# Tokenise on short columns, value products straight from the weights, and projection parts moved into the last head

## The chip, the cores and the metric

The kernel runs on the eight cores of one Trainium2 chip, one batch row on each core, with no exchange between them. The time is that of the slowest core, in microseconds of the device.

## The reference

An audio tower. The first two parts are what the change touches; seven more (an expert-choice feed-forward, a selective scan, a top-2 feed-forward, full attention, a wave feed-forward, window attention, another top-2 feed-forward) follow, each on a layer norm of `h` and added to it.

```
x: 8 x 375 x 64;  kernel: 9 x 64 x 128
wsq   = sum over 9 frames and 64 channels of x*x          # 367 frames
wnorm = sqrt(max(wsq, 0))
scale = 1 if wnorm < 1 else 1 / (wnorm + 1e-7)
v     = conv(x, kernel) * scale                           # 367 x 128
v_norm = max(abs(v), 1e-7)
h     = relu(tanh(v_norm * lam) * (v / v_norm) + bias)

q, k, v = layernorm(h) @ wq.T + bq, ... wk ..., ... wv ...   # 8 heads of 32
ph    = phazor / |phazor| * exp(-|phazor|)                # complex, per head 32 x 32
state[t] = sum over s <= t of init * ph**(t-s) * k[s,i] v[s,j]  +  last * ph**(t+1)
out[t,j] = sum over i of q[t,i] * real(state[t])[i,j]
h     = h + out @ wout.T + bias
```

## The kernel before

A core keeps its 367 frames in columns and the 128 channels in partitions. The work is written as blocks, one queue of instructions for each engine in written order, with semaphores between them; nothing reorders it.

**Tokenise.** ACT squares x, PE sums the channels with a matrix of ones onto all 128 partitions, and DVE adds neighbours at distances 1, 2 and 4 and then a ninth frame (L344, L345). ACT takes the root, DVE adds epsilon and inverts it (L358, L359); PE has meanwhile made the convolution in five products (L279) and goes through 23 filling products of `keep_clock` (L386), whose result nobody reads. DVE makes v, its magnitude, the two clips of v/eps (L365, L366), ACT the tanh (L305), DVE the product and ACT bias and ReLU into `hidden` (L308). Then LayerNorm: a centring product (L403), squares, a variance as one column for each chunk of 128 frames (L408), and three products that spread it back (L415). POOL builds tables of powers of the phazor in `levels` (L132 to L141), the carries (L177 to L180, the turn over a whole span) and the products of the odd frames; the same with the start values makes `phz_drive`, the factors for the inputs.

**Phazor.** A head's 1024 pairs lie as eight tiles of 128 lanes; time goes in eight spans of 46 frames, two frames a block. So there are 64 steps, n = 0 to 63, head h = n // 8 and span c = n % 8. For a head PE lays k and q on lanes (`fill_k` L553, `fill_q` L562) and the eight tiles of v (`fill_v` L575); before, v is made once for four heads (`fill_rows`, L612, read by DVE with its bias at L976) and a selector matrix `head_pick` spreads the head's rows over the lanes. DVE multiplies v by k into u (L917). In each step POOL multiplies u with the drive table (`drive`, L800), PE adds blocks (L587), DVE carries the last state in (L943), scans (L920) and turns it back (L934), PE adds the parts (L603), DVE multiplies with q into z (L959), and PE sums rows of z (L645). ACT makes odd products and drive products for coming heads tile by tile (L166, L196). What a block of two frames leaves out, its own and its preceding input, is the near work: products of q and k on POOL (L824, L825) with weights from `near_factors` and `near_weights`, PE's `sum_same` and `sum_last` (L619), DVE's products with v (L967, L972), and four near projections (L697, L699) in front of the two projections of `head_out` (L703). DVE adds their sum to `hidden` (L1007).

## Time and profile before

| | |
|---|---|
| median of 3 runs | 645.83 us (645.61 to 682.92) |
| the profiled execution | 644.29 us |
| span of its slowest core, core 0 | 642.5 us, mean granted clock 0.877 |
| span of its fastest core, core 3 | 630.5 us, mean granted clock 0.925 |
| busy on core 0 | PE 539.5, DVE 464.4, ACT 305.5, POOL 261.9 us |

The busy shares are means over nine parts with different limits. Tokenise and the phazor attention take the first 243 us of core 0, and only their rows tell about the change. A row of the timeline gives the start in the span, the time that the group took, the engine, line, operation and tiles, and in brackets how long the engine had been idle before and what ended that. The granted clock is the share of TensorE's full clock.

### The profile page before, as it was taken

What the parts mean: (1) busy time and instruction counts of PE and PEld (TensorE: products, weight loads), DVE (VectorE), ACT (ScalarE), POOL (GpSimd) and SP (SyncE); (2) the same over time, 40 slices, a digit from 0 to 9 for tenths busy, and PEclk for the clock granted to TensorE, in tenths of its full rate; (3) what the DMA queues carried; (4) which work ended last, traced back from release to release, by engine and by line L of the source; (5) the groups of instructions that cost most, each with busy time, mean ns of one, the idle gap of its engine ahead of it and who ended that gap; (6) DMA issues with size and microseconds to landing.
All of it is one profiled execution on the core that took longest, in us unless ns stands there. A gap on an engine that the chain in (4) does not pass through costs nothing. (4 is left out here: it accounts for less than half of the span.)

```text
span 642.5 us, 11310 instructions; the slowest of 8 cores (630.5 to 642.5 us)
## 1 busy us (share of the span) xinstructions
PE 539.5 (84%) x4178; PEld 317.8 (49%) x4178; DVE 464.4 (72%) x889; ACT 305.5 (48%) x712; POOL 261.9 (41%) x291
## 2 busy tenths in 40 slices
PE   6878889899899779994688889999898477789993
PEld 4534444444444446561243437778644211257783
DVE  6558999999999974646999993578562899723211
ACT  4460865644650005237465550533225599965540
POOL 4987899988875622005666650111200000000000
PEclk9799999999999999886688888899969755599997
DMA  6002100010010005800000000000070000000000
GB/s 149 13 1 84 64 14 14 3 24 3 1 25 2 2 2 163 257 1 1 0 1 1 1 1 1 0 2 2 2 244 20 0 1 1 1 1 1 0 1 12
DMA packets 10872, 17.86 MB, mean 28 GB/s; under 512 B 4321, under 2 KB 9410, under 8 KB 10050
## 3 DMA queue, kind: packets, MB, share of 16 engines
q1 hardware_dynamic: 10818, 17.15, 9.2%
q8 instruction: 33, 0.54, 0.3%
q14 instruction: 21, 0.17, 0.1%
HBM read 15.45 MB, written 0.19 MB: 24 GB/s over the span
## 5 line engine op out<-in xcount | busy, mean ns | idle before, releaser
L800 POOL TENSOR_TENSOR phz_driven<-phz_u,phz_drive 128x736 f32<-128x736 f32 x64 | 103.4, 1620 | 22.4 <-PE ps L587 19.9
L603 PE MATMUL ps<-phz_back,ident 64*64 64x184 f32 x1024 | 54.3, 326 | 15.6 <-DVE phz_z L959 15.2
L920 DVE TENSOR_TENSOR_SCAN ps<-phz_decays,ps 128x400 f32<-128x400 f32 x64 | 63.7, 995 | 2.7 <-DVE ps L943 0.2
L587 PE MATMUL ps<-phz_driven,ident 64*64 64x184 f32 x1024 | 57.3, 337 | 8.6 <-POOL phz_driven L800 6.3
L1361 POOL TENSOR_TENSOR ssm_h<-ssm_u,ssm_b_lane 128x734 f32<-128x734 f32 x31 | 50.6, 1633 | 26.1 <-ACT ssm_b_lane L1337 26.1
L934 DVE TENSOR_TENSOR phz_back<-ps,phz_turn 128x736 f32<-128x736 f32 x64 | 59.2, 924 | 2.2
L2030 PE MATMUL ps<-wave_wav,wave_pick 128*32 128x367 f32 x256 | 41.5, 796 | 19.5 <-ACT wave_wav L2056 19.5
L196 ACT ACTIVATE phz_prod<-phz_turn,phz_starts 128x46 f32<-128x46 f32 x224 | 51.9, 331 | 9.2 <-POOL phz_turn L133 9.2
L587 PEld LDWEIGHTS ps<-phz_driven,ident 64*64 64x64 f32 x1024 | 33.8, 132 | 43.7 <-issue 21.7
L1282 PE MATMUL ps<-ssm_hc,ident 128*128 128x367 f32 x128 | 54.5, 559 | 0.0
L1439 DVE TENSOR_TENSOR_SCAN ssm_h<-ps,ssm_h 128x734 f32<-128x734 f32 x32 | 53.6, 1679 | 0.8 <-POOL ssm_h L1361 0.8
L603 PEld LDWEIGHTS ps<-phz_back,ident 64*64 64x64 f32 x1024 | 36.3, 133 | 29.4 <-DVE phz_back L934 24.3
L1526 PEld LDWEIGHTS ps<-moe_w,moe_hid 128*128 128x128 f32 x384 | 46.2, 196 | 3.5 <-issue 0.6
L1526 PE MATMUL ps<-moe_w,moe_hid 128*128 128x128 f32 x384 | 46.2, 279 | 0.0
L1516 PE MATMUL ps<-normed,moe_w 128*128 128x367 f32 x128 | 44.2, 490 | 0.5 <-DVE normed L440 0.5
L1571 ACT ACTIVATE moe_hid<-ps,moe_b 128x367 f32<-128x367 f32 x64 | 33.6, 563 | 20.0 <-PE ps L1516 19.1
L575 PE MATMUL ps<-phz_v_rows,phz_lane_pick 32*128 32x367 f32 x96 | 42.2, 519 | 0.0
L2141 POOL MEMSET win_mask<- 128x256 f32 x1 | 0.3, 311 | 102.0 <-DVE hidden L2116 102.0
L917 DVE TENSOR_TENSOR phz_u<-ps,phz_k_rep 128x367 f32<-128x367 f32 x64 | 34.1, 532 | 5.1 <-PE ps L575 4.6
L386 PEld LDWEIGHTS ps<-centre,ident 128*128 128x128 f32 x240 | 33.8, 207 | 7.6 <-issue 5.5
L386 PE MATMUL ps<-centre,ident 128*128 128x128 f32 x240 | 37.5, 297 | 0.0
L2050 ACT ACTIVATE wave_wav<-wave_idx 128x2208 f32<-128x2208 int32 x16 | 32.5, 2028 | 3.9 <-DVE wave_idx L2105 3.9
(443 smaller groups left out, 994.8 us busy)
## 6 DMA issues: line engine op xcount, KB each, us to landing
moe_w<-in_moe_w SPq DMA_DIRECT2D x4, 2048.0 KB
moe_w<-in_moe_w SPq DMA_DIRECT2D x2, 1024.0 KB, 6.3
phz_drive<-phz_drive SPq DMA_DIRECT2D x16, 92.0 KB, 2.2
phz_wk<-in_wk_w SPq DMA_DIRECT2D x1, 512.0 KB
phz_wq<-in_wq_w SPq DMA_DIRECT2D x1, 512.0 KB
moe_gamma<-in_moe_gamma SPq DMA_DIRECT2D x1, 512.0 KB
moe_b<-in_moe_b SPq DMA_DIRECT2D x1, 512.0 KB
tok_w<-in_tok_kernel SPq DMA_DIRECT2D x1, 256.0 KB, 3.6
```

The source lines that it names most:

```text
L196: ins = self.nc.scalar.activation(self.in_block(self.prod[c], p)[:, :, tile, :], self.in_block(self.turn, p)[:, :, tile, :], ACT.Copy, sca ...
L386: nc.tensor.matmul(g.ps[:, SPARE_BANK, 0:DIM], g.ident[:, :], g.centre[:, :], start=True, stop=True)
L587: ins = nc.tensor.matmul(rows_of_blocks()[to * HALF:(to + 1) * HALF, x, :, :, TERMS:].rearrange("p a k c -> p k a c"), g.ident[rows, rows] ...
L603: ins = nc.tensor.matmul(out[to * HALF:(to + 1) * HALF, :].rearrange("p (a c) -> p a c", c=SPAN), g.ident[rows, rows], back[n % 2][rows, x ...
L800: nc.gpsimd.tensor_tensor(driven[n % 2][:, :, :, :], u[h % 2][:, :, c * SPAN:(c + 1) * SPAN].unsqueeze(1).broadcast_to(shape), g.drive_tab ...
L920: nc.vector.tensor_tensor_scan(g.ps[:, STATE_BANK, 0:2 * SCANNED], decays[n // SPANS % 2][:, :, :, :].rearrange("p t k c -> p (t k c)"), b ...
L934: tt(back[n % 2][:, :, :, :, :].rearrange("p x a k (m q) -> p (x a) k m q", q=STRIDE), blocks, turns, ALU.mult).then_inc(turned, 1)
L1282: ins = nc.tensor.matmul(g.ps[:, Y_BANKS[k], 0:FRAMES], g.ident[:, :], hc[st % RING][:, k, :], start=(st == 0), stop=(st == states - 1))
L1361: nc.gpsimd.tensor_tensor(h[st % 4][:, :, :], u[:, :, :], b_lane[st % RING][:, :].unsqueeze(1).broadcast_to([DIM, parts, FRAMES]), ALU.mul ...
L1439: nc.vector.tensor_tensor_scan(flat, d_a[st % sides], flat, 0.0, ALU.mult, ALU.add).then_inc(scanned, 1)
L1516: nc.tensor.matmul(g.ps[:, k, 0:FRAMES], w.w1[:, e, k * DIM:(k + 1) * DIM], x[:, 0:FRAMES], start=True, stop=True).then_inc(up_ready, 1)
L1526: ins = nc.tensor.matmul(out, hid[e % 2][:, k, c * DIM:(c + 1) * DIM], w.w2[:, e, k, :], start=(k == 0), stop=(k == inner - 1))
```

## The change

- **Norm of patches.** POOL adds the four window sums on 64 partitions. PE makes from them one column for each chunk (L286), ACT the root of 128x3, DVE epsilon and inverse of 128x3 (L379, L380). PE spreads it with three products (L297) between the third and the fourth product of the convolution, and ACT copies the spread scale out of PSUM.
- **Tanh beside the clips.** ACT makes magnitude and tanh while DVE clips; DVE takes the maximum with tanh(eps), the product, and then bias and ReLU (L393, L395). LayerNorm's root table is asked for before `hidden` is there.
- **Clock filling.** 16 filling products at the start, 14 after the convolution, where there were none and 23.
- **First head's values.** The value weights come first among the early transfers, with a semaphore of their own. DVE lays the first head's weights on lanes (`v_lanes`, L473, L477), and eight products make v from `normed` (L601), in four PSUM banks; the bias goes into u (L995). The row product follows the fourth tile, and ACT reads it. The second head has two banks.
- **First drives.** ACT makes eight of the drive products (L193) behind the norm, POOL three larger ones, and the drive sums come in halves, the half that crosses to other partitions first. Drive 0 is made in two halves (L915).
- **POOL's order.** Carries, odd sums, levels, near keys and the near factors move behind drives.
- **Last head.** The near sums of the second group come at spans 1 and 3 instead of 5 and 7; `project_near` with four near products and the first head group's projection stands in step 61; the last row sums are split at the last span; one projection remains behind them.

```diff
+            nc.gpsimd.memset(windows[:, FRAMES:], 1.0).then_inc(window_ready, 1)
+            pool.wait_ge(squared, 1)
+            summed = Steps(pool, window_step)
+            for i in range(3):
+                count = IN_LEN - 2 * 2 ** i + 1
+                summed(nc.gpsimd.tensor_tensor(sums[i + 1][:, 0:count], sums[i][:, 0:count], sums[i][:, 2 ** i:2 ** i + count],
+                                               ALU.add))
+            nc.gpsimd.tensor_tensor(windows[:, 0:FRAMES], sums[3][:, 0:FRAMES], sums[0][:, TAPS - 1:TAPS - 1 + FRAMES],
+                                    ALU.add).then_inc(window_ready, 1)
...
-            tables.carries()
...
+            keep_clock(nc, g, 16)
             pe.wait_ge(ones_ready, 1)
-            pe.wait_ge(squared, 1)
-            nc.tensor.matmul(g.ps[:, 0, 0:IN_LEN], g.ones[0:IN_CH, :], sq[:, :], start=True, stop=True).then_inc(sizes_ready, 1)
+            pe.wait_ge(window_ready, 2)
+            for c in range(CHUNKS):
+                ins = nc.tensor.matmul(g.ps[:, SIZE_BANK, c:c + 1], windows[:, c * DIM:(c + 1) * DIM], g.ones[0:IN_CH, 0:1],
+                                       start=True, stop=True)
+            ins.then_inc(sizes_ready, 1)

             pe.wait_ge(x_loaded, 16)
             pe.wait_ge(loaded, 48)
             for m in range(TAPS // 2 + 1):
                 k = DIM if m < TAPS // 2 else IN_CH
-                ins = nc.tensor.matmul(g.ps[:, 1, 0:FRAMES], w2[0:k, m, :], taps2[0:k, 2 * m:2 * m + FRAMES], start=(m == 0),
+                if m == TAPS // 2 - 1:
+                    pe.wait_ge(inverted, 1)
+                    for c in range(CHUNKS):
+                        ins = nc.tensor.matmul(g.ps[:, SCALE_BANK, c * DIM:(c + 1) * DIM],
+                                               size[:, c:c + 1].broadcast_to([DIM, DIM]), g.ident[:, :], start=True, stop=True)
+                    ins.then_inc(scale_spread, 1)
+                ins = nc.tensor.matmul(g.ps[:, CONV_BANK, 0:FRAMES], w2[0:k, m, :], taps2[0:k, 2 * m:2 * m + FRAMES], start=(m == 0),
                                        stop=(m == TAPS // 2))
             ins.then_inc(conv_ready, 1)
-            pe.wait_ge(cleared, 4)
-
-            keep_clock(nc, g, 23)
-
-            pe.wait_ge(y_ready, 2)
+
+            keep_clock(nc, g, 14)
+
+            pe.wait_ge(hidden_ready, 1)
...
-            nc.scalar.activation(scale[:, :], scale[:, :], ACT.Sqrt).then_inc(norm_ready, 1)
-            act.wait_ge(size_ready, 1)
+            act.wait_ge(sizes_ready, 1)
+            nc.scalar.activation(size[:, :], g.ps[:, SIZE_BANK, 0:CHUNKS], ACT.Sqrt).then_inc(norm_ready, 1)
+            nc.scalar.activation(th_eps[:, :], eps7[:, :], ACT.Tanh, scale=lam)
+            act.wait_ge(scale_spread, 1)
+            nc.scalar.copy(scale[:, :], g.ps[:, SCALE_BANK, 0:FRAMES]).then_inc(scale_copied, 1)
+            act.wait_ge(v_ready, 1)
+            nc.scalar.activation(vn[:, :], v[:, :], ACT.Abs).then_inc(abs_ready, 1)
...
+            TurnTables(nc, g, 0, slice(0, 1)).drive_products_by_tile(range(TILES), (0,), (0,)).then_inc(even_ready, 1)
...
-            done(nc.vector.tensor_scalar(scale[:, :], scale[:, :], eps, 1.0, ALU.add, ALU.max))
-            done(nc.vector.reciprocal(scale[:, :], scale[:, :]))
+            done(nc.vector.tensor_scalar(size[:, :], size[:, :], eps, 1.0, ALU.add, ALU.max))
+            nc.vector.reciprocal(size[:, :], size[:, :]).then_inc(inverted, 1)
+
+            dve.wait_ge(g.wv_loaded, 16)
+            lay_on_lanes(nc.vector.tensor_copy, g.v_lanes, g.wv[:, 0:WIDTH]).then_inc(g.values_laid, 1)
+
             dve.wait_ge(conv_ready, 1)
-            done(tt(v[:, :], g.ps[:, 1, 0:FRAMES], scale[:, :], ALU.mult))
-            done(stt(vn[:, :], v[:, :], -1.0, v[:, :], ALU.mult, ALU.max))
-            nc.vector.tensor_scalar(vn[:, :], vn[:, :], eps, None, ALU.max).then_inc(size_ready, 1)
-
-            done(nc.vector.tensor_scalar(v[:, :], v[:, :], 1.0 / eps, 1.0, ALU.mult, ALU.min))
-            done(nc.vector.tensor_scalar(v[:, :], v[:, :], -1.0, None, ALU.max))
+            dve.wait_ge(scale_copied, 1)
+            tt(v[:, :], g.ps[:, CONV_BANK, 0:FRAMES], scale[:, :], ALU.mult).then_inc(v_ready, 1)
+
+            dve.wait_ge(v_ready, 1)
+            done(nc.vector.tensor_scalar(cut[:, :], v[:, :], 1.0 / eps, 1.0, ALU.mult, ALU.min))
+            done(nc.vector.tensor_scalar(cut[:, :], cut[:, :], -1.0, None, ALU.max))
             dve.wait_ge(tanh_ready, 1)
-            tt(v[:, :], v[:, :], th[:, :], ALU.mult).then_inc(y_ready, 1)
+            done(stt(cut[:, :], th[:, :], th_eps[:, 0:1], cut[:, :], ALU.max, ALU.mult))
+            dve.wait_ge(params_loaded, 48)
+            nc.vector.tensor_scalar(g.hidden[:, :], cut[:, :], bias[:, 0:1], 0.0, ALU.add, ALU.max).then_inc(hidden_ready, 1)

             dve.wait_ge(cleared, 4)
             nc.vector.tensor_reduce(g.own_row[:, :], g.ident[:, :].rearrange("p (h j) -> p j h", j=WIDTH), AX_X, ALU.add)
-            for k in range(2):
-                lay_on_lanes(nc.vector.tensor_copy, g.head_pick[k], g.ident[:, k * WIDTH:(k + 1) * WIDTH])
+            lay_on_lanes(nc.vector.tensor_copy, g.head_pick, g.ident[:, WIDTH:2 * WIDTH])
...
-    FIRST_V_BANKS = (V_BANK, STATE_BANK)
+    FIRST_V_BANKS = (V_BANK, STATE_BANK, Z_BANK, CROSSED_BANK)
...
+                if h == 0:
+                    nc.tensor.matmul(g.ps[:, v_bank(n), 0:FRAMES], g.v_lanes[:, t, :], g.normed[:, 0:FRAMES],
+                                     start=True, stop=True).then_inc(v_filled, 1)
+                    return
...
+            def project_near():
+
+                pe.wait_ge(last_out, 2)
+                for group in range(2):
+                    nc.tensor.matmul(g.ps[:, KQ_BANK, 0:FRAMES], g.wout_rows[:, group, :], near_same[:, group, :],
+                                     start=(group == 0), stop=False)
+                    nc.tensor.matmul(g.ps[:, KQ_BANK, 1:FRAMES:STRIDE], g.wout_rows[:, group, :], near_last[:, group, :],
+                                     start=False, stop=False)
+                pe.wait_ge(out_copied, 1)
+                nc.tensor.matmul(g.ps[:, KQ_BANK, 0:FRAMES], g.wout[:, 0, :], head_out[:, 0, :], start=False, stop=False)
+
+            half, last_span = SPANS // 2 * SPAN, (SPANS - 1) * SPAN
...
-            fill_rows(0)
+            pe.wait_ge(g.wv_loaded, 16)
             fill_k(0)
+            pe.wait_ge(g.values_laid, 1)
             for n in range(TILES):
                 fill_v(n)
+                if n == 3:
+                    fill_rows(0)
...
+                if h == HEADS - 1:
+                    if c == 1:
+                        sum_same(1)
+                    if c == 3:
+                        sum_last(1)
+                    if c == 5:
+                        project_near()
...
-            sum_rows(HEADS - 1, by_column, slice(half, three_quarters))
-            sum_rows(HEADS - 1, by_column, slice(three_quarters, FRAMES))
-            pe.wait_ge(last_out, 2)
-            for group in range(2):
-                nc.tensor.matmul(g.ps[:, KQ_BANK, 0:FRAMES], g.wout_rows[:, group, :], near_same[:, group, :],
-                                 start=(group == 0), stop=False)
-                nc.tensor.matmul(g.ps[:, KQ_BANK, 1:FRAMES:STRIDE], g.wout_rows[:, group, :], near_last[:, group, :],
-                                 start=False, stop=False)
+            sum_rows(HEADS - 1, by_column, slice(half, last_span))
+            sum_rows(HEADS - 1, by_column, slice(last_span, FRAMES))
+            keep_clock(nc, g, IN_NORM)
             pe.wait_ge(out_copied, 2)
-            for group in range(2):
-                ins = nc.tensor.matmul(g.ps[:, KQ_BANK, 0:FRAMES], g.wout[:, group, :], head_out[:, group, :],
-                                       start=False, stop=(group == 1))
-            ins.then_inc(projected, 1)
+            nc.tensor.matmul(g.ps[:, KQ_BANK, 0:FRAMES], g.wout[:, 1, :], head_out[:, 1, :], start=False, stop=True
+                             ).then_inc(projected, 1)
             keep_clock(nc, g, AT_END)
...
+            def make_first_drives():
+
+                tables = TurnTables(nc, g, 0, slice(0, 1))
+                for c, p in ((1, 0), (0, 1), (1, 1)):
+                    ins = tables.drive_product(c, p)
+                done(ins)
+                pool.wait_ge(g.even_ready, 1)
+                tables.drive_sums(slice(1, 2)).then_inc(drives_ready, 1)
+                done(tables.drive_sums(slice(0, 1)))
+
+            def drive_first():
+
+                for x in range(2):
+                    if x:
+                        pool.wait_ge(crossed[0], 32)
+                    pool.wait_ge(u_done, TILES // 2 * (x + 1))
+                    shape = [DIM, 2, HALF_TILES, SPAN]
+                    tiles = slice(x * HALF_TILES, (x + 1) * HALF_TILES)
+                    ins = nc.gpsimd.tensor_tensor(
+                        driven[0][:, :, tiles, :], u[0][:, tiles, 0:SPAN].unsqueeze(1).broadcast_to(shape),
+                        g.drive_tab[0][:, 0, :, x, :, :], ALU.mult)
+                ins.then_inc(drive_done, 1)
...
-            make_drives(0, 0)
-            start_levels(1, 2)
-            make_odd(0)
+            make_first_drives()
             for n in range(steps):
                 h, c = divmod(n, SPANS)
                 pair, at = divmod(n, 2 * SPANS)
-                drive(h, c)
+                if n:
+                    drive(h, c)
+                else:
+                    drive_first()
+                    TurnTables(nc, g, 0).carries().then_inc(carries_ready, 1)
+                    make_odd(0)
 ...
+                if n == 1:
+                    start_levels(1, 2)
+                if n == 2:
+                    near_keys(0)
...
-                if n == 4:
-                    near_factors()
...
+                if n == 20:
+                    near_factors()
...
+                    dve.wait_ge(carries_ready, 1)
...
-            multiply_last_v(1)
+                if h == HEADS - 1 and c == 2:
+                    multiply_v(1)
+                if h == HEADS - 1 and c == 4:
+                    multiply_last_v(1)
```

Of PE's instructions from the start of the program to the first blocks, before (L386 is `keep_clock`, L612 `fill_rows`, L575 `fill_v`):

```order
L273 MATMUL ps<-tok_sq,ones 128x375
L279 MATMUL ps<-tok_taps,tok_w 128x367 x5
L386 MATMUL ps<-centre,ident 128x128 x23
L403 MATMUL ps<-hidden,centre 128x367
...
L612 MATMUL ps<-normed,phz_wv 128x367
L553 MATMUL ps<-normed,phz_wk 128x367
L575 MATMUL ps<-phz_v_rows,phz_head_pick 128x367 x8
L553 MATMUL ps<-normed,phz_wk 128x367
L562 MATMUL ps<-normed,phz_wq 128x367
L587 MATMUL ps<-phz_driven,ident 64x2x4x23 x8
```

The same stretch after (L412 is `keep_clock`, L601 the value products, L647 `fill_rows`):

```order
L412 MATMUL ps<-centre,ident 128x128 x16
L286 MATMUL ps<-ones,tok_windows 128x1 x3
L300 MATMUL ps<-tok_taps,tok_w 128x367 x3
L297 MATMUL ps<-ident,tok_size 128x128 x3
L300 MATMUL ps<-tok_taps,tok_w 128x367 x2
L412 MATMUL ps<-centre,ident 128x128 x14
L429 MATMUL ps<-hidden,centre 128x367
...
L581 MATMUL ps<-normed,phz_wk 128x367
L601 MATMUL ps<-normed,phz_v_lanes 128x367 x4
L647 MATMUL ps<-normed,phz_wv 128x367
L601 MATMUL ps<-normed,phz_v_lanes 128x367 x4
```

The convolution is cut by the spread, filling products stand at two places, and the row product went from the head of the values to their middle.

Of POOL's queue around drive 0 (L800), before:

```order
L132 TENSOR_TENSOR phz_drive<-phz_prod 128x2x184
L133 TENSOR_TENSOR phz_drive<-phz_prod 128x2x184
L136 COPY phz_turn<-phz_unit 128x32
L141 TENSOR_TENSOR phz_small<-phz_turn 128x32 x2
...
L141 TENSOR_TENSOR phz_small<-phz_turn 128x32x2 x2
L132 TENSOR_TENSOR phz_turn<-phz_small 128x16x2
L133 TENSOR_TENSOR phz_turn<-phz_small 128x16x2
L132 TENSOR_TENSOR phz_turn<-phz_prod 128x184
L133 TENSOR_TENSOR phz_turn<-phz_prod 128x184
L800 TENSOR_TENSOR phz_driven<-phz_u,phz_drive 128x736
```

And after (drive 0 is the pair at L915, drive 1 is L852):

```order
L915 TENSOR_TENSOR phz_driven<-phz_u,phz_drive 128x2x184 x2
L177 COPY phz_carry<-phz_turn 128x16
L178 COPY phz_carry<-phz_turn 128x16
L179 COPY phz_carry<-phz_turn 128x16
L180 TENSOR_SCALAR phz_carry<-phz_turn 128x16
L132 TENSOR_TENSOR phz_turn<-phz_prod 128x184
L133 TENSOR_TENSOR phz_turn<-phz_prod 128x184
L852 TENSOR_TENSOR phz_driven<-phz_u,phz_drive 128x736
L136 COPY phz_turn<-phz_unit 128x32
L141 TENSOR_TENSOR phz_small<-phz_turn 128x32 x2
```

Levels and odd sums stood ahead of the first drive; now carries and odd sums stand behind it, and the levels behind the second.

Of PE's queue at the end of the phazor stage, before (L697 to L703 are the projections):

```order
L645 MATMUL ps<-phz_z,phz_row_pick 32x91 x2
L645 MATMUL ps<-phz_z,phz_crossed_pick 32x91 x2
L697 MATMUL ps<-phz_near_same,phz_wout_rows 128x367
L699 MATMUL ps<-phz_near_last,phz_wout_rows 128x183
L697 MATMUL ps<-phz_near_same,phz_wout_rows 128x367
L699 MATMUL ps<-phz_near_last,phz_wout_rows 128x183
L703 MATMUL ps<-phz_head_out,phz_wout 128x367 x2
```

And after, from step 61 on (L622 adds blocks, L638 parts, L680 rows; L693 to L698 and L753 are the projections):

```order
L638 MATMUL ps<-phz_back,ident 64x184 x8
L693 MATMUL ps<-phz_near_same,phz_wout_rows 128x367
L695 MATMUL ps<-phz_near_last,phz_wout_rows 128x183
L693 MATMUL ps<-phz_near_same,phz_wout_rows 128x367
L695 MATMUL ps<-phz_near_last,phz_wout_rows 128x183
L698 MATMUL ps<-phz_head_out,phz_wout 128x367
L680 MATMUL ps<-phz_z,phz_row_pick 32x184 x2
L680 MATMUL ps<-phz_z,phz_crossed_pick 32x184 x2
L622 MATMUL ps<-phz_driven,ident 64x2x4x23 x8
...
L412 MATMUL ps<-centre,ident 128x128 x2
L753 MATMUL ps<-phz_head_out,phz_wout 128x367
```

Five of the six projections went from behind the last row sums to a place ahead of the last step's blocks.

## Rows read from the trace of the kernel before

**Rows 1.** The page's first line: span of the slowest core, range of cores.

```profile
span 642.5 us, 11310 instructions; the slowest of 8 cores (630.5 to 642.5 us)
```

**Rows 2.** Timeline, DVE on core 0, 8 to 22: start, us, group, idle before.

```profile
8.93 1.70 DVE L344 TENSOR_TENSOR tok_sums<-tok_sums 128x374 f32<-128x374 f32 x3
...
13.28 2.45 DVE L359 RECIPROCAL tok_scale<-tok_scale 128x367 f32<-128x367 f32 x1
15.76 0.54 DVE L361 TENSOR_TENSOR tok_v<-ps,tok_scale 128x367 f32<-128x367 f32 x1
...
17.40 0.80 DVE L365 TENSOR_SCALAR tok_v<-tok_v 128x367 f32<-128x367 f32 x1
...
18.92 0.67 DVE L368 TENSOR_TENSOR tok_v<-tok_v,tok_th 128x367 f32<-128x367 f32 x1
```

**Rows 3.** Timeline, ACT on core 0, 17 to 72.

```profile
17.51 0.51 ACT L305 ACTIVATE tok_th<-tok_vn 128x367 f32<-128x367 f32 x1 [4.45 <-DVE tok_vn L363]
...
20.24 1.28 ACT L423 ACT_TABLE_LOAD   x1
...
64.14 7.40 ACT L166 ACTIVATE phz_prod<-phz_turn,phz_next 128x46 f32<-128x46 f32 x32 [5.43 <-POOL phz_turn L133]
```

**Rows 4.** Timeline, PE on core 0, 6 to 36 (a product is two passes).

```profile
6.80 5.53 PE L279 MATMUL ps<-tok_taps,tok_w 128*128 128x367 f32 x10 [1.40 <-DMA tok_w<-in_tok_kernel]
12.26 5.40 PE L386 MATMUL ps<-centre,ident 128*128 128x128 f32 x46
20.27 0.89 PE L403 MATMUL ps<-hidden,centre 128*128 128x367 f32 x2 [2.61 <-ACT hidden L308]
...
26.58 1.53 PE L612 MATMUL ps<-normed,phz_wv 128*128 128x367 f32 x2
...
28.91 6.12 PE L575 MATMUL ps<-phz_v_rows,phz_head_pick 128*128 128x367 f32 x16 [0.18 <-DVE phz_v_rows L976]
```

**Rows 5.** Timeline, POOL on core 0, two of its drives.

```profile
35.68 1.60 POOL L800 TENSOR_TENSOR phz_driven<-phz_u,phz_drive 128x736 f32<-128x736 f32 x1 [0.89 <-DVE phz_u L917]
...
53.14 1.62 POOL L800 TENSOR_TENSOR phz_driven<-phz_u,phz_drive 128x736 f32<-128x736 f32 x1 [2.96 <-PE ps L587]
```

**Rows 6.** Timeline, PE on core 0, the end of the phazor stage.

```profile
239.84 0.89 PE L697 MATMUL ps<-phz_near_same,phz_wout_rows 128*128 128x367 f32 x2
...
241.80 1.40 PE L703 MATMUL ps<-phz_head_out,phz_wout 128*128 128x367 f32 x4
```

**Rows 7.** Timeline, POOL on core 0, the same pair at two times.

```profile
9.66 1.11 POOL L141 TENSOR_TENSOR phz_small<-phz_turn 128x32 f32<-128x32 f32 x2
...
29.65 0.50 POOL L141 TENSOR_TENSOR phz_small<-phz_turn 128x32 f32<-128x32 f32 x2
```

**Rows 8.** Windows, core 0: stretch, length, PE busy (instructions), granted clock, DMA share, GB/s.

```profile
22.00:23.00 1.00, 0.85 (x4) 0.50 0.00 0
28.00:29.00 1.00, 0.82 (x4) 1.00 0.00 0
```

**Rows 9.** Timeline, PE on core 3, first and last of LayerNorm.

```profile
18.69 0.88 PE L403 MATMUL ps<-hidden,centre 128*128 128x367 f32 x2 [1.22 <-ACT hidden L308]
...
23.52 0.88 PE L612 MATMUL ps<-normed,phz_wv 128*128 128x367 f32 x2 [0.18 <-DVE normed L440]
```

**Rows 10.** Windows, core 3, the same columns.

```profile
19.00:23.00 4.00, 3.44 (x25) 1.00 0.02 2
```

**Rows 11.** Windows, core 0, POOL busy in four stretches.

```profile
19.90:21.30 1.40, 1.36 (x5) 0.93 0.00 0
29.30:35.00 5.70, 3.62 (x12) 1.00 0.16 35
49.10:53.10 4.00, 1.00 (x4) 1.00 0.00 0
...
37.30:64.10 26.80, 22.58 (x29) 0.94 0.15 49
```

**Rows 12.** Timeline, DVE on core 0, its last near product.

```profile
238.53 0.35 DVE L972 TENSOR_TENSOR phz_near_last<-ps,phz_v_rows 128x183 f32<-128x183 f32 x1 [1.52 <-PE ps L619]
```

## What the change will do, told before it was run

> **What bounds the kernel now.** I read the page, then the cores, then the timeline of each engine in the 60 us that the change touches. The profiled execution took 644.29 us and its slowest core, core 0, spans 642.5, so 1.79 lie around it; the fastest, core 3, ended 12 us earlier [rows 1]. I work on core 0. Up to the first drive of POOL the kernel is a single file. DVE adds the window sums (three in 1.70, a fourth at their mean of 0.57), inverts 128x367 values in 2.45, forms v at 15.76, then goes through magnitude, clips and the tanh product alone; the first clip starts at 17.40, the product at 18.92 [rows 2]. ACT's tanh takes 0.51 and waits 4.45 for DVE, and only after the ReLU does it load the root table (20.24, 1.28), which stands in front of the norm's squares [rows 3]. PE begins LayerNorm at 20.27 after 2.61 idle and has `normed` in use at 26.58 [rows 4]. The first drive starts at 35.68, waiting for DVE's last u, and ends at 37.28 [rows 5]. From there POOL sets the pace through the first two heads, with waits between; then PE, DVE and ACT share each step. What ends the phazor stage is a run of projections on PE from 239.84 to 243.20 [rows 6].
>
> **Tokenise, sums and inverse.** Four sums leave DVE: 1.70 + 0.57 = 2.2 (rounded down for overlap). The inverse could start at 13.28 - 2.2 = 11.05 [rows 2]. They go to POOL, which is idle there, but POOL then works beside DVE's small operations. POOL's first 128x32 pair took 1.11 beside DVE's sums and a later one 0.50 [rows 7], so overlap costs something; I charge 0.5 of the 2.2. Two operations on 128x3 replace the 2.45: each is bounded by nothing and the 0.57 of a 367-column sum, and with three columns nearer to nothing: 0.2 each, 0.4. Inverse done: 11.05 + 0.5 + 0.4 = 11.95.
>
> The Trainium skill ("SBUF — State Buffer", section "Who interferes with whom") has a rule that speaks against this move: a VectorE instruction with two SBUF inputs and a GpSimd instruction that reads SBUF exclude each other for a whole instruction, whichever starts first. The 1.11 against 0.50 agrees in sign. With a charge for every sum instead of my 0.5 the time is that of the first rival.
>
> **Spread, convolution, v.** The column comes back over three products between the third and fourth product of the convolution. 46 passes of that shape took 5.40 [rows 4], so six take 0.7, with the way into PSUM 0.9: 12.85. Two convolution products follow. Before, ten passes took 5.53, 1.11 a product [rows 4], on a cold engine; after the 16 filling products I expect a warm one. A warm 367-column product lies between 0.61 (two in 1.40, the last 0.17 being taken as the drain) [rows 6] and 0.765 (eight in 6.12, where DVE also paced them) [rows 4]; I take 0.72 throughout. 12.85 + 1.44 + 0.17 = 14.45, and v, 0.54, ends at 15.0 against 16.30. ACT's copy of the scale runs under the two products. Gain 1.3; with cold products 0.5.
>
> **v to LayerNorm.** Before, 20.27 - 16.30 = 3.97. Now ACT makes magnitude and tanh (0.51 each, under the two clips) while DVE does the clips (18.92 - 17.40 = 1.52 together), then a joint maximum and product (0.67) [rows 2], then bias and ReLU in place of ACT's pass, about 0.65 as the clips' mean is. With the handover to PE that is 2.9, so LayerNorm starts at 17.9: 2.35 earlier in all. DVE loses one selector layout, which was hidden, and gains the lanes of the value weights before v: it waits there for the weights' DMA, now first in the early list. If that DMA were late, v would wait; until 14.45 it has cover.
>
> **LayerNorm.** On core 0 L403 to L612 took 26.58 - 20.27 = 6.31, and the granted clock there was 0.50 (the 1.2 GHz level), after 2.61 idle [rows 4, 8]. On core 3, with 1.22 idle, the clock stayed at 1.00 (2.4 GHz) and the same stretch took 23.52 - 18.69 = 4.83 [rows 9, 10]. After the change 14 filling products (28 passes, 3.3) stand from 14.45 to 17.75, so PE hardly idles: I take core 3's time, -1.48. The table load now precedes `hidden`: on core 0 the load ended 20.24 + 1.28 - 20.27 = 1.25 after L403 began, while the product is there after 0.89 [rows 3, 4]: 0.4. Values can start at 17.9 + 6.31 - 1.48 - 0.4 = 22.3, that is 4.25 earlier. ACT's eight even products (32 such took 7.40 [rows 3], so 1.9) come behind its last norm operation, beside the end of the norm on DVE and PE; if half stuck out, the read of k would be 0.9 later, which four banks of values cover.
>
> **First values to the first drive.** Before, 37.28 - 26.58 = 10.7. The row product and DVE's bias pass came first, and two banks made PE and DVE alternate. Now ten products run through four banks (one k, eight values, one row product): 10 x 0.72 + 0.17 = 7.37, then the last u 0.53, half a drive 0.84 and handovers 0.16: 8.9, so -1.8. POOL's drive sums, done at 29.3 before (where its levels begin), lose the carries and one product ahead of them and are done near 27.5, before the fifth u. At 0.61 a product 1.1 more is gained; at 0.765 0.4 less. The first drive ends 4.25 + 1.8 = 6.0 earlier, near 31.3.
>
> **What POOL gets instead.** Levels 1 and 2 and the odd sums were done before drive 0, under the values: 3.62 busy from 29.3 to 35.0. Carries were at 19.9, 1.36 [rows 11]. Both now come behind drive 0, and DVE's first `carry` waits for the carries. On POOL's queue that is +3.6 and about +1.2 of work. Against it stand its waits up to ACT's odd products at 64.14 (which waited 5.43 on POOL) [rows 3]: in 37.30 to 64.10 POOL was busy 22.58 of 26.80, and 2.96 of the rest is one wait in front of a drive [rows 5, 11]. These 3.8 (without 0.4 of seams between instructions) are filled. The near factors with their 1.0 busy before 53.1 [rows 11] go to steps 20 to 22, where they are late for nothing before head 3's near work. +3.6 + 1.2 - 3.8 - 1.0 = 0, with handovers +0.1. The price if the waits don't vanish is the second rival. A point at which DVE stands still is the wait for carries: behind it are its first scans; 1.2 after drive 0 is before the second step's blocks are added, so I charge nothing.
>
> **The end.** Four near products and one head product leave the last chain: 239.84 to 241.80 is 1.96 [rows 6], and the first of the two in 1.40 about 0.6, part of it under ACT's copy: -2.0. The wait of 1.52 for the last near sums also leaves DVE's queue in front of the last z [rows 12]. But the same five products, 1.96 + 0.6 = 2.6, now stand on PE in step 61, in front of the blocks that the last scan needs. No row gives PE's slack in that step, so from 0 to 2.6 of it is paid; the engines share the steps rather evenly there, so I take most, +1.9. Between -2.0 (all hidden) and +1.4 (all paid and the wait kept) I take -0.5.
>
> **Sum.** -6.0 + 0.1 - 0.5 = -6.4: 637.9 for a run like the profiled one. The median lies 1.54 above it: 645.83 - 6.4 = **639.4 us**. Cores 0, 1, 4 and 5 stay the last; a core that was warm in LayerNorm gains 1.5 less but was ahead.
>
> **Rivals.**
> - *Sums wait for each other* (0.12). Each of POOL's four sums and DVE's operation beside it exclude each other, at the 1.11 - 0.50 = 0.61 that the first pair shows. Then 2.4 instead of 0.5 is charged: +1.9, **641.3**. For it: that pair [rows 7]. Against it: DVE's sums beside that very pair took 0.57 each, as the product for v took (0.54) [rows 2].
> - *The moved POOL work finds no gaps* (0.12). POOL's waits came from PE and DVE, which keep their pace; then +3.8 comes back, **643.2**. For it: the 2.96 wait was released by PE, not by POOL. Against it: PE's blocks themselves follow POOL's drives two steps earlier, and the chain reaches ACT's odd products, which waited on POOL.
> - *Slower: PE stays at half clock* (0.05). If the gap between the spread and `hidden` drops the granted clock to 0.50 and it stays until the values are made, LayerNorm gives back 1.5, twelve products at 1.11 instead of 0.72 cost 4.7, two of the convolution 0.8: +7.0, **646.4**, slower than before. It decides from the point where the clock is 0.50 beyond the fourth value product. Against it: before, the clock was back at 1.00 by 28 [rows 8], and less idle time stands ahead.
> - *More than forecast* (0.16): products at 0.61 (-1.1), no charge on POOL's sums (-0.5), and the end wholly hidden (-1.5): **636.3**.
>
> **How the numbers follow.** The forecast has 0.55. 2% is about what one can tell from no change here: below 632.9 or above 658.7. None of the cases gets there but by a sum of errors: faster 0.03, same 0.96, slower 0.01. For the range, the forecast's own bounds (0.4 on the products, 0.5 on v, -1.5 and +1.9 at the end, 0.5 at POOL) give 637 to 642; the larger gain and the POOL rival reach 634.8 and 643.8, and the slower case is left out.
>
> **What would show it.** Right: LayerNorm's first product near 17.9 with a granted clock of 1.00 from there to 30; the first drive's second half ending near 31.3; POOL's 2.96 wait gone and ACT's 32-block odd products starting near 58; a single projection after the last row sums. Wrong: PE idle for over 2 us before LayerNorm, value products over 0.9 apart, a wait of DVE for the carries or of PE's last blocks behind the near projections, or heads 1 and 2 that end at the old time.

## The result, and the profile after

The changed kernel took 648.35 us (median; 647.42 to 681.7) against 645.09 of the kernel before, a ratio of 1.0051 with an interval of 1.003 to 1.0073. Forecast were 639.4 and a range of 634.8 to 643.8: wrong, and on the wrong side. Executions in which one die ended over 1% behind the other, or that took over 1.5% more than the fastest of their kernel, are left out of the ratios with an interval here and below, even where it was cores at a lower clock that held the die back; a ratio "of the medians" has all of them.

The table of the cores tells at once that not all of them got slower (columns: span, mean granted clock).

```profile
core 0: 636.1 us, clock 0.883
core 1: 634.1 us, clock 0.885
core 2: 644.8 us, clock 0.837
core 3: 645.1 us, clock 0.838
...
core 7: 646.1 us, clock 0.835
```

Cores 0 and 1 gained 6.4 and 7.0 (642.5 and 641.1 before). Cores 2 to 7 lost, at a lower clock; core 3, with 630.5, was the fastest before. So the first question is where cores 1 and 3 part. Up to the first drive they hardly do: its second half starts at 29.41 and 29.30. PE's timeline of core 1 answers to [rows 4, 9]:

```profile
16.84 0.89 PE L429 MATMUL ps<-hidden,centre 128*128 128x367 f32 x2
...
21.73 0.89 PE L581 MATMUL ps<-normed,phz_wk 128*128 128x367 f32 x2 [0.18 <-DVE normed L466]
22.45 2.63 PE L601 MATMUL ps<-normed,phz_v_lanes 128*128 128x367 f32 x8
24.91 0.78 PE L647 MATMUL ps<-normed,phz_wv 128*128 128x367 f32 x2
25.53 2.63 PE L601 MATMUL ps<-normed,phz_v_lanes 128*128 128x367 f32 x8
28.00 0.78 PE L581 MATMUL ps<-normed,phz_wk 128*128 128x367 f32 x2
```

And the same end of the values on core 3:

```profile
22.33 2.63 PE L601 MATMUL ps<-normed,phz_v_lanes 128*128 128x367 f32 x8
24.80 0.78 PE L647 MATMUL ps<-normed,phz_wv 128*128 128x367 f32 x2
25.41 2.83 PE L601 MATMUL ps<-normed,phz_v_lanes 128*128 128x367 f32 x8
28.07 0.93 PE L581 MATMUL ps<-normed,phz_wk 128*128 128x367 f32 x2
```

The second four value products take 2.63 on core 1 and 2.83 on core 3. The windows say why (stretch, length, PE busy, granted clock, DMA share, GB/s). Core 3:

```profile
26.00:27.00 1.00, 1.00 (x5) 1.00 0.04 8
27.00:28.00 1.00, 1.00 (x4) 0.82 0.38 88
...
60.00:160.00 100.00, 97.91 (x1094) 0.81 0.04 11
188.00:189.00 1.00, 1.00 (x28) 0.81 0.00 0
190.00:191.00 1.00, 0.98 (x17) 0.97 0.08 16
```

Core 1:

```profile
27.00:28.00 1.00, 1.00 (x5) 1.00 0.32 76
60.00:160.00 100.00, 90.19 (x1178) 1.00 0.04 9
```

On core 3 the granted clock falls to 0.81 at 27 us, between the levels of 1.2 and 2.4 GHz, and stays there until 190, where it rises again although the same steps go on and PE had no pause (1.00 busy at 188 to 189). On core 1 it never falls there. At 1.00 PE is 90% busy in the phazor steps and waits for DVE and POOL; at 0.81 it is 98% busy and has become the bound. The stage's end on DVE, core 1 and then core 3:

```profile
235.52 0.60 DVE L1089 SCALAR_TENSOR_TENSOR hidden<-ps,phz_ob,hidden 128x367 f32<-128x367 f32 x1 [1.93 <-PE ps L753]
```

```profile
246.18 0.60 DVE L1089 SCALAR_TENSOR_TENSOR hidden<-ps,phz_ob,hidden 128x367 f32<-128x367 f32 x1 [3.00 <-PE ps L753]
```

That is 10.7 us between two cores that ran alike for 27 us. Behind the stage core 1 needs 634.1 - 235.5 = 398.6 and core 3 645.1 - 246.2 = 398.9, so the difference lies in the phazor steps.

The level is no new one. The kernel before shows it in the next stage, the expert feed-forward, in two windows of cores 0 and 3:

```profile
260.00:280.00 20.00, 19.70 (x64) 0.81 0.57 159
```

```profile
260.00:280.00 20.00, 18.84 (x84) 1.00 0.14 39
```

On core 0 of the kernel before it fell at 256 us and rose at 420. So it stood in the trace before the forecast was made, in a stage that the change doesn't touch, and the prediction does not use it.

### The profile page after: what moved, and what is told of

Read it like the earlier page. It is cut to its first block and busy times, and to the rows that moved or that the text cites. A ratio compares the mean times of both kernels' runs of the same rounds, so it can differ in the third digit from the quotient of the medians.

```text
span 646.1 us, 11393 instructions; the slowest of 8 cores (634.1 to 646.1 us)
## 1 busy us (share of the span) xinstructions
PE 559.9 (87%) x4206; PEld 331.2 (51%) x4206; DVE 461.7 (71%) x884; ACT 307.9 (48%) x722; POOL 263.8 (41%) x298
## 5 line engine op out<-in xcount | busy, mean ns | idle before, releaser
L852 POOL TENSOR_TENSOR phz_driven<-phz_u,phz_drive 128x736 f32<-128x736 f32 x63 | 101.9, 1618 | 26.8 <-PE ps L622 25.4
L638 PE MATMUL ps<-phz_back,ident 64*64 64x184 f32 x1024 | 60.0, 354 | 10.7 <-DVE phz_z L1041 9.7
L622 PE MATMUL ps<-phz_driven,ident 64*64 64x184 f32 x1024 | 62.2, 362 | 4.1 <-POOL phz_driven L852 2.0
L622 PEld LDWEIGHTS ps<-phz_driven,ident 64*64 64x64 f32 x1024 | 36.0, 144 | 45.1 <-issue 30.0
L193 ACT ACTIVATE phz_prod<-phz_turn,phz_starts 128x46 f32<-128x46 f32 x232 | 53.9, 330 | 10.5 <-POOL phz_turn L133 10.5
L638 PEld LDWEIGHTS ps<-phz_back,ident 64*64 64x64 f32 x1024 | 40.9, 147 | 23.8 <-DVE phz_back L1014 18.4
L610 PE MATMUL ps<-phz_v_rows,phz_lane_pick 32*128 32x367 f32 x96 | 49.0, 594 | 0.0
L412 PE MATMUL ps<-centre,ident 128*128 128x128 f32 x258 | 41.1, 303 | 1.9 <-POOL centre L253 1.9
L412 PEld LDWEIGHTS ps<-centre,ident 128*128 128x128 f32 x258 | 37.3, 213 | 9.1 <-issue 5.0
L2112 PEld LDWEIGHTS ps<-wave_wav,wave_pick 128*32 128x32 f32 x256 | 9.2, 152 | 49.9 <-ACT wave_wav L2138 29.8
L1041 DVE TENSOR_TENSOR phz_z<-ps,phz_q_rep 128x368 f32<-128x368 f32 x64 | 33.9, 529 | 1.1 <-PE ps L638 1.1
```

The costliest lines, as they stand in the source:

```text
L193: ins = self.nc.scalar.activation(self.in_block(self.prod[c], p)[:, :, tile, :], self.in_block(self.turn, p)[:, :, tile, :], ACT.Copy, sca ...
L412: nc.tensor.matmul(g.ps[:, SPARE_BANK, 0:DIM], g.ident[:, :], g.centre[:, :], start=True, stop=True)
L622: ins = nc.tensor.matmul(rows_of_blocks()[to * HALF:(to + 1) * HALF, x, :, :, TERMS:].rearrange("p a k c -> p k a c"), g.ident[rows, rows] ...
L638: ins = nc.tensor.matmul(out[to * HALF:(to + 1) * HALF, :].rearrange("p (a c) -> p a c", c=SPAN), g.ident[rows, rows], back[n % 2][rows, x ...
L852: nc.gpsimd.tensor_tensor(driven[n % 2][:, :, :, :], u[h % 2][:, :, c * SPAN:(c + 1) * SPAN].unsqueeze(1).broadcast_to(shape), g.drive_tab ...
```

## The experiments

Each expectation is quoted as it was put down before the run. The last column names, for the one execution that was profiled, the cores at 0.81 (or less, where half clock mixes in) over 60 to 160 us. a to d, e to h, i to m and n to s ran on four different chips, each beside the kernel before.

| kernel | median, us | before beside it | ratio (interval) | cores at 0.81 |
|---|---|---|---|---|
| a no start fill | 647.97 | 644.35 | 1.0076 (1.005 to 1.0102) | all eight |
| b no middle fill | 649.44 | 644.35 | 1.0088 (1.0063 to 1.0112) | all eight |
| c start fill 8 | 649.45 | 644.35 | 1.0074 (1.0045 to 1.0103) | 0 to 3 |
| d before + start fill | 655.43 | 644.35 | 1.0102 (0.9991 to 1.0214) | 0, 1 |
| e two banks | 640.25 | 644.73 | 0.9942 (0.9924 to 0.996) | none |
| f no fill | 650.82 | 644.73 | 1.01 (1.008 to 1.012) | 4 to 7 |
| g wait for k | 648.95 | 644.73 | 1.0065, of the medians | 4 to 7 |
| h before + four banks | 643.66 | 644.73 | 0.9986 (0.9975 to 0.9998) | none |
| i unit weights | 633.67 | 638.65 | 0.9911 (0.9885 to 0.9938) | none |
| j before, dense picks | 639.43 | 638.65 | 1.0005 (0.9985 to 1.0025) | none |
| k two banks, old end | 635.29 | 638.65 | 0.9945 (0.9918 to 0.9973) | none |
| m three banks | 637.84 | 638.65 | 0.9911 (0.9877 to 0.9944) | none |
| n changed, again | 648.05 | 643.82 | 1.006 (1.0045 to 1.0075) | all eight |
| o unit weights, again | 638.79 | 643.82 | 0.9916 (0.9896 to 0.9936) | none |
| p two banks, again | 638.8 | 643.82 | 0.993 (0.9909 to 0.9951) | 0, 1 |
| q two banks, old end, again | 641.47 | 643.82 | 0.9948 (0.9929 to 0.9967) | none |
| r two banks, wait for k | 640.72 | 644.45 | 0.9941 (0.992 to 0.9963) | none |
| s before, dense picks, again | 654.02 | 644.45 | 1.0148, of the medians | 2 to 5 |

**Is it the filling?** Theory U puts the fall down to PE working without a pause from 1.9 us on, D to the new order of the first heads, C to chance. a takes out the first of these lines, b the second, f both; c has 8 for the 16.

```diff
-            keep_clock(nc, g, 16)
-            keep_clock(nc, g, 14)
```

d puts the 16 at the start of the kernel before.

```diff
+            pe.wait_ge(cleared, 4)
+            keep_clock(nc, g, 16)
             pe.wait_ge(ones_ready, 1)
```

> The changed kernel without the 16 filling products at its start. Theory U (unbroken work): the granted clock of 0.81 from 27 to 190 us on cores 2 to 7 comes from TensorE working without a pause from 1.9 us on. Then all eight cores show 1.00 from 30 to 190 and the time is 636.5 to 639, as cores 0 and 1 of the changed kernel (spans 636.1 and 634.1) give it. Theory D (density): the new order of the first heads itself keeps TensorE too busy; the 0.81 stays on six cores or all and the time is 647 to 650. Theory C (chance): pairs of cores fall or escape by chance, whatever stands at the start; again 647 to 650 with one or two pairs at 1.00.

> The changed kernel without the 14 filling products between convolution and LayerNorm, those at the start kept. Theory U: a pause of some 3 us ahead of LayerNorm breaks the run of TensorE; no 0.81 after it, but LayerNorm itself at 0.50 as on core 0 before (+1.5 us): 638 to 641. Theories D and C: 0.81 from about 28 us as in the changed kernel, 647 to 651.

> The changed kernel with 8 filling products at the start instead of 16, so that TensorE works from 1.9 to about 5 us and then pauses until the window sums come at 7.5 to 8. Theory U: the run of TensorE begins anew at 7.5, the values end before it is long enough, 0.81 is absent on all or nearly all cores: 636.5 to 639. Theories D and C: 647 to 650.

> The kernel before with 16 filling products put at its start and nothing else. Theory U: its pauses ahead of LayerNorm (1.2 to 2.6 us) stay, so no 0.81 before 243 us and the time of the kernel before, 643.5 to 646. If the filling at the start alone were enough to bring the lower clock, 0.81 from about 28 us and 650 to 655. Theory D: no 0.81, 643.5 to 646. Theory C: some pairs fall to 0.81 even here.

U fell. In a PE is idle until 7.56, in b LayerNorm runs at 0.50 after a pause, and all eight cores still go to 0.81, at 28 to 31 us. Core 0 of a:

```profile
28.00:29.00 1.00, 1.00 (x5) 1.00 0.20 45
30.00:31.00 1.00, 1.00 (x3) 0.81 0.01 1
```

Of these three only c let four cores go, and that shows no effect of the filling: in one execution of the changed kernel itself cores 0 to 3 kept a mean clock of 0.88 beside 0.83 to 0.84 on the others. d, without any change in the values, sent cores 0 and 1 to 0.81 at 13 us, just behind the convolution, whose ten passes there took 3.54 where they took 5.53 before [rows 4]: filling in front of it can do it too. Its ratio (0.9991 to 1.0214) is no evidence by itself, as only some of its executions fell. What is common to a, b, c, f and the changed kernel is where it falls, in the second half of the value products.

**Is it the values' spacing?** e changes only the number of banks, so that a product waits for DVE again; h gives four banks to the kernel before; g puts a pause ahead of the values.

```diff
-    FIRST_V_BANKS = (V_BANK, STATE_BANK, Z_BANK, CROSSED_BANK)
+    FIRST_V_BANKS = (V_BANK, STATE_BANK)
```

```diff
             pe.wait_ge(g.values_laid, 1)
+            pe.wait_ge(k_read, 1)
```

> The changed kernel with the first head's values in two banks instead of four, so that each product waits for DVE again. Theory N: the ten products of the values, back to back at full clock, are what tips TensorE into 0.81 at 27 to 29 us. Then with a product each 0.76 instead of 0.61 the 0.81 is absent on all or most cores, the first drive ends about 1.2 later, and the time is 638 to 641. Theory T: what stands ahead (convolution, filling and a norm at full clock) has already decided it; the 0.81 stays and the time is 648 to 650.

> The changed kernel without the 16 and without the 14 filling products. Theory T: with TensorE idle at the start and for 3 us ahead of LayerNorm the 0.81 is gone, LayerNorm at 0.50 costs 1.5: 638.5 to 641. Theory N: the values still run back to back, 0.81 from about 30 us on all cores, 648 to 651.

> The changed kernel with one wait more: the value products start only when ACT has read k, a pause of TensorE of about 0.8 behind the first product of k. Theory N: if so short a pause breaks the run, no 0.81 and 637.5 to 640; if not, 0.81 some us later and 648 to 650. Theory T: 0.81 as in the changed kernel, 648 to 650.

> The kernel before with four banks for the first head's values instead of two and nothing else, so that its eight value products follow each other at 0.61 to 0.65 instead of 0.765. Theory N: 0.81 from 33 to 35 us on many cores and 648 to 652, in spite of a first drive that ends about 1 us earlier. Theory T: no 0.81 before 243 us, 643 to 645.

e beats both kernels: 640.25, 0.9942 of before. It keeps the order of the first heads, so theory D falls too. Its products on core 3 (the second two wait 0.30 for DVE, and the last four take 2.98 where core 1 of the changed kernel took 2.63):

```profile
22.35 1.40 PE L601 MATMUL ps<-normed,phz_v_lanes 128*128 128x367 f32 x4
24.04 1.50 PE L601 MATMUL ps<-normed,phz_v_lanes 128*128 128x367 f32 x4 [0.30 <-DVE phz_u L995]
25.38 0.78 PE L647 MATMUL ps<-normed,phz_wv 128*128 128x367 f32 x2
26.00 2.98 PE L601 MATMUL ps<-normed,phz_v_lanes 128*128 128x367 f32 x8
```

A pause of 0.81 us in front of them (g) was not enough. But h contradicts theory N: eight products at 0.65, nearly as close as in the changed kernel, and no 0.81. Core 4 of h, which was at 1.00 in LayerNorm too:

```profile
25.21 5.20 PE L575 MATMUL ps<-phz_v_rows,phz_head_pick 128*128 128x367 f32 x16 [0.18 <-DVE phz_v_rows L976]
```

What differs is what is multiplied: in h the weights are a selector, almost all zeros.

**Is it the operands?** i keeps every instruction of the changed kernel and changes the numbers in the weights; j puts dense weights into h (and lets DVE wait for them). In both the first head's values are other numbers than the reference's.

```diff
-            lay_on_lanes(nc.vector.tensor_copy, g.v_lanes, g.wv[:, 0:WIDTH]).then_inc(g.values_laid, 1)
+            lay_on_lanes(nc.vector.tensor_copy, g.v_lanes, g.ident[:, 0:WIDTH]).then_inc(g.values_laid, 1)
```

```diff
-                lay_on_lanes(nc.vector.tensor_copy, g.head_pick[k], g.ident[:, k * WIDTH:(k + 1) * WIDTH])
+                lay_on_lanes(nc.vector.tensor_copy, g.head_pick[k], (g.ident if k else g.wv)[:, k * WIDTH:(k + 1) * WIDTH])
```

> The changed kernel, but the first head's lanes are laid from the unit matrix instead of the value weights: the same instructions, shapes, banks and waits, weights that are almost all zero (so the first head's values are other numbers than the reference's). Theory P (operands): it is products of dense numbers, back to back, that bring the 0.81; then it is absent on all or most cores and the time is 637 to 640. Theory R (run length): what counts is that products follow each other without a pause, whatever they multiply; 0.81 from 27 us as in the changed kernel, 647 to 650.

> The kernel before with four banks for the first head's values, as in the run before it, and the first head's selectors laid from the value weights instead of the unit matrix (so the first head's values are other numbers than the reference's). Theory P: the eight products at 0.64 are now of dense numbers, and 0.81 shows before 243 us on several cores, 646 to 651. Theory R: nothing but numbers has changed, no 0.81 before 243 us, 642 to 645.

> The changed kernel with two banks and with the end of the kernel before: near sums of the second group at spans 5 and 7, all six projections behind the last row sums, no project_near. The two-bank kernel without this took 0.9942 of before. If moving the projections gains what the prediction put on it (0.5), this one is 640.5 to 641.3; if the whole 2.0 is gained, 642 to 642.8; if the projections in step 61 cost more than they give, 639 or less.

> The changed kernel with three banks for the first head's values, between the two of which one gives 640.25 and the other 648.35. If the 0.81 is tipped by how closely the value products follow each other, some pairs of cores show it and some not, 640 to 648, by chance of the run; if DVE already paces three banks as it does two, 639 to 641 without it; if TensorE runs unpaced, 647 to 649.

These four ran on another chip, on which the kernel before took 638.65 and no profile showed a lasting 0.81, in j as little as in i. They tell nothing of the cause, nor does m tell anything of three banks. So the decisive ones were run again, with the changed kernel on the same chip.

> The changed kernel as it is, to stand beside the next three on the same chip. If the 0.81 belongs to the kernel: 0.81 from 27 us on several cores and 0.5% or more above before. If it belongs to the chip (the chip of the last four runs showed none): no lasting 0.81, and a ratio to before of about 0.99.

> The changed kernel with the first head's lanes laid from the unit matrix (the first head's values are other numbers). Theory P (operands): no 0.81 where the changed kernel beside it shows one, ratio to before 0.985 to 0.995. Theory R (run length): 0.81 and time as the changed kernel's.

> The changed kernel with two banks for the first values: no 0.81 before 243 us and a ratio to before of 0.993 to 0.996 again, on whatever chip.

> Two banks and the end of the kernel before, beside the two-bank kernel on the same chip: 0.5 us slower than it if the prediction's term for the end holds, 2 us if the whole chain of projections is gained, faster than it if the projections in step 61 cost more.

Core 3 of n and core 3 of o:

```profile
60.00:160.00 100.00, 97.67 (x1090) 0.81 0.04 10
```

```profile
60.00:160.00 100.00, 91.31 (x1190) 0.99 0.04 11
```

On core 0 the first four value products take 2.63 in both, before the clock falls; the instructions are the same, the numbers are not, and the time is 648.05 against 638.79. Theory P holds, and the way back holds too:

> The kernel before with four banks and the first head's selectors laid from the value weights (the first head's values are other numbers), repeated. Theory P (operands): 0.81 before 243 us on several cores, 1.005 to 1.012 of before. Theory R (run length): no 0.81 there, 0.997 to 1.000 of before. If even the kernel before shows a clock of 1.00 all through 250 to 420 on all cores, the chip is again one that doesn't tell them apart.

> The changed kernel with two banks and a wait of the value products for ACT's read of k. If the pause thins the values further: no pair of cores at 0.81 before 243 us in any run, first drive 0.5 to 0.8 later than with two banks alone, 0.993 to 0.996 of before. If the pause doesn't matter: as the two-bank kernel, with a pair at 0.81 now and then.

Core 4 of s falls to 0.81 at 31 us, behind eight products as close as in h:

```profile
26.20 5.22 PE L576 MATMUL ps<-phz_v_rows,phz_head_pick 128*128 128x367 f32 x16 [0.17 <-DVE phz_v_rows L977]
31.25 0.93 PE L554 MATMUL ps<-normed,phz_wk 128*128 128x367 f32 x2
```

```profile
30.00:31.00 1.00, 1.00 (x5) 1.00 0.38 79
32.00:33.00 1.00, 0.34 (x2) 0.81 0.00 0
60.00:160.00 100.00, 97.45 (x1103) 0.81 0.07 20
```

s lies 1.5% above before, where h with its selectors lay at 0.9986, on another chip; the selectors were not run beside s, so n against o is the clean pair. Two banks thin the values enough in most executions, not in all: in the profile of p the pair of cores 0 and 1 fell at 28 us all the same, and that execution took 647.82; one of q's four took 648.38, with cores 2 and 3 at a mean clock of 0.84. r, with the pause on top, had none in its profile, at 0.9941; p and r can't be told apart by their intervals.

**The end.** q puts the old end back into p. On cores at 1.00 throughout, p ends the stage like core 2, q like core 1:

```profile
235.87 0.60 DVE L1089 SCALAR_TENSOR_TENSOR hidden<-ps,phz_ob,hidden 128x367 f32<-128x367 f32 x1 [1.93 <-PE ps L753]
```

```profile
231.80 0.35 DVE L1044 TENSOR_TENSOR phz_near_last<-ps,phz_v_rows 128x183 f32<-128x183 f32 x1 [1.51 <-PE ps L654]
...
236.50 0.60 DVE L1076 SCALAR_TENSOR_TENSOR hidden<-ps,phz_ob,hidden 128x367 f32<-128x367 f32 x1 [3.90 <-PE ps L742]
```

0.6 between these two; 1.5 where q's last sums wait longer (its cores 0, 4 and 6 end at 237.5). Core 3 of q ends at 240.63, with the clock at 0.50 from 235 to 238, behind the waits of its last steps. The times of the two kernels don't settle the size: the intervals of 0.993 and 0.9948 overlap.

## Why the prediction was wrong

**The step that failed** is "First values to the first drive". It priced ten products back to back on a warm engine as a gain only (0.72 each, with 0.61 as the better case), put the price of their effect on the clock at nothing, and went on with the pace of the steps unchanged. The runs put in its place: those products, of dense numbers, at 0.61, take the clock to 0.81 on the cores that don't escape, and for 163 us of phazor steps. On one chip that is 244.44 (n) against 235.36 (o) at the stage's end of core 3: +9.1, more than all that was gained. That the slowest core counts makes it the kernel's time.

**The slower rival** had the right engine and a clock, and 646.4, but the wrong mechanism: a fall to 0.50 through idling, in LayerNorm. The clock fell because of work, to another level, in the values. (On core 0 PE did idle, by 2.17 in front of the spread, and ran at 0.50 from 13 to 15; it was back at 1.00 by 16, before LayerNorm, and core 0 was not among the slow cores.) Its argument against itself ("less idle time stands ahead") says nothing of this level.

**The terms on the cores that kept 1.00** add up well, on core 0 partly by luck. The forecast was worked on core 0; core 1 came out ahead of it:
- On core 1 LayerNorm starts at 16.84 for 17.9 and the values at 21.73 for 22.3, on core 0 at 19.73 and 24.14; the granted clock is 1.00 there on both, as forecast.
- The charge of 0.5 for POOL's sums was too small. While they run, DVE's 128x64 operations take 0.84 and 1.00 where a later one takes 0.23. Core 3's DVE:

```profile
5.57 0.84 DVE L355 TENSOR_TENSOR tok_t<-tok_inv 128x64 f32<-128x64 f32 x1
6.44 1.00 DVE L356 TENSOR_TENSOR tok_t<-tok_t,tok_mag 128x64 f32<-128x64 f32 x1
...
7.70 0.23 DVE L358 TENSOR_TENSOR tok_inv<-tok_inv,tok_t 128x64 f32<-128x64 f32 x1
```

  That is the first rival's mechanism, with 0.71 for an operation just ahead: 1.9 in all. The rule of mutual exclusion weighed in the prediction (the Trainium skill, "SBUF — State Buffer", "Who interferes with whom") agrees with these rows. On core 3 the chain was done earlier nevertheless: the inverse ended at 10.91 + 0.18 = 11.09, for 11.95. On core 0, where DVE's first operation on the phazor waited for its DMA until 5.13 (3.42 on core 3, and 5.07 on core 0 before), the sharing showed: DVE came to the last of its turns (L365) at 10.41, before (L339) at 8.80. The inverse ended at 12.45 there, and PE, idle until then, made the spread and the last two products of the convolution partly at half clock:

```profile
12.51 1.65 PE L297 MATMUL ps<-ident,tok_size 128*128 128x128 f32 x6 [2.17 <-DVE tok_size L380]
13.95 2.53 PE L300 MATMUL ps<-tok_taps,tok_w 128*128 128x367 f32 x4
```

  Core 1 took 0.94 and 1.59 for them. So v ended at 17.05 on core 0, later than the 16.30 of before, where 15.0 was forecast.
- The second half of drive 0 starts at 29.41 (0.90 long) on core 1, where 31.3 was forecast as its end; there it waits 1.12 for the DMA that crosses the drive table, no longer for a u. On core 0 it ends at 32.26.
- ACT's 32-block products start at 56.97 for 58 (58.93 on core 0), and POOL's wait of 2.96 [rows 5] is gone. POOL and ACT of core 1:

```profile
29.41 0.90 POOL L915 TENSOR_TENSOR phz_driven<-phz_u,phz_drive 128x368 f32<-128x368 f32 x1 [1.12 <-DMA phz_drive<-phz_drive]
```

```profile
56.97 7.40 ACT L166 ACTIVATE phz_prod<-phz_turn,phz_next 128x46 f32<-128x46 f32 x32 [8.71 <-POOL phz_turn L133]
```

  So the second rival, moved POOL work that finds no gaps, did not come.
- The end gained 0.6 to 1.5 for 0.5: the last add now waits 1.93, not 3.9.
- Together 6.4 and 7.0 on cores 0 and 1 for 6.4. That core 0 hits the sum is luck: 5.0 instead of 6.0 were gained at the first drive and 5.8 at the stage's end (243.24 to 237.48), and the rest behind it, where nothing was changed. The kernel without the fall (o, 638.79 against 643.82) gained 5.0.
- Two sums of the prediction are off: 13.28 - 2.2 is 11.08 and not 11.05, and in the last term -2.0 + 1.9 is -0.1 where -0.5 was taken, and -2.0 + 2.6 gives 0.6, not the bound of +1.4. Neither decides.

What stays open: why a given pair of cores escapes. In other executions of the same changed kernel it was cores 2 and 3, or 6 and 7, that kept the higher mean clock, so which pair it is changes from one to the next, as theory C has it. On core 0 of the changed kernel PE had idled 2.17 in front of the spread, on core 1, its neighbour, only 0.28, and both escaped. And d shows that the values are not the only place where it can begin. What ends the 0.81 is open as well.

## What to carry to other kernels

Before closing up the gaps between matrix products, look in the whole trace, also in stages that stay as they are, for levels of the granted clock between half and full, and read how busy PE is in the steps that would follow at that level: here 90% at 1.00 left less than the 19% that 0.81 takes. Price a denser run of products as a risk to the clock of what stands behind it (about 160 us in these traces), and pace it by a cheap resource: with two banks the first drive on core 1 of e ended at 29.90 + 0.89 = 30.8 instead of 30.3, and the kernel took 638.8 (p) instead of 648.05 (n). An experiment with unit weights tells whether numbers or instructions are the cause, and for the same reason never stands for the real time.

## What the runs showed of the hardware

- Products of dense numbers brought the granted clock to 0.81, the same instructions with unit weights did not (648.05 and 638.79).
